# The last chunk's tail in two parts of two tiles each, with a PSUM bank for every layer of each part

**Profiler page.** How to read it: one execution, slowest core, us unless ns; L and a number is a source line. 1 busy time by engine, 2 the same in 40 slices (tenths; PEclk the granted TensorE clock), 3 DMA queues, 4 the chain that set the end, 5 groups by cost and what they waited for, 6 DMA issues and landing times.

```text
span 896.5 us, 16023 instructions
## 1 busy us (share of the span) xinstructions
PE 705.6 (79%) x5912; PEld 270.8 (30%) x5912; DVE 712.4 (79%) x1017; ACT 524.6 (59%) x1194; POOL 345.1 (38%) x342
## 2 busy tenths in 40 slices
PE   1767788898999899999998999883666675667664
PEld 0443333333323323322232455531111221221212
DVE  7778877898799999899964264749999989989981
ACT  2522546776777777888888746553333553553543
POOL 9200221111111013010110332001899999999981
PEclk9965879998999999999998999996776977786775
DMA  4352113100100000000000000000000000000000
GB/s 117 80 89 46 52 27 81 25 2 3 37 2 2 2 1 3 1 2 2 2 3 1 1 1 27 27 30 24 0 1 0 1 5 8 1 12 1 1 13 12
DMA packets 20885, 16.71 MB, mean 19 GB/s; under 512 B 3984, under 2 KB 19525, under 8 KB 20805
## 3 DMA queue, kind: packets, MB, share of 16 engines
q1 hardware_dynamic: 20804, 15.67, 8.0%
HBM read 11.01 MB, written 4.46 MB: 17 GB/s over the span
## 4 chain that ended last, share of the span: by engine, by line
PE 37%; DVE 32%; POOL 10%; issue 10%; ACT 6%; DMA 2%; SPq 2%; DVEq 0%; ACTq 0%; POOLq 0%
DVE maxcol L1498 18%; PE bank L781 11%; PE bank L763 6%; POOL arena_v L582 4%; PE bank L744 4%; DVE arena_v L1726 4%; POOL arena_v L554 4%; PE bank L935 3%; ACT probs L1249 2%; DVE xn L1391 2%; DVE arena_v L1587 2%; PE bank L881 2%; DMA arena_k<-split_parts 1%; PE bank L750 1%; ACT bank L1331 1%
## 5 line engine op out<-in xcount | busy, mean ns | idle before, releaser
L1498 DVE TENSOR_REDUCE maxcol<-bank 128x2 f32<-128x1024 f32 (+3 forms) x320 | 323.2, 1060 | 52.8 <-PE bank L750 28.2
L1249 ACT ACTIVATE probs<-bank 128x512 f32<-128x512 f32 (+3 forms) x640 | 300.3, 536 | 89.3 <-PE bank L763 83.1
L539 POOL TENSOR_SCALAR_AFFINE_SELECT probs<-probs 128x256 f32<-128x256 f32 x128 | 52.0, 406 | 413.9 <-ACT probs L1249 413.8
L781 PE MATMUL bank<-probs,arena_v 128*32 128x256 f32 (+3 forms) x2560 | 192.0, 380 | 0.5 <-POOL probs L539 0.5
L935 PE MATMUL bank<-arena_k,sel 32*128 32x512 f32 x512 | 100.3, 839 | 86.2 <-DVE arena_v L1587 81.6
L1726 DVE TENSOR_TENSOR_SCAN arena_v<-bank,carry,arena_v 128x512 f32<-128x512 f32 x128 | 156.9, 1267 | 11.6 <-POOL arena_v L554 10.9
L1331 ACT ACTIVATE bank<-bank,neg_ag 128x512 f32<-128x512 f32 x128 | 79.2, 657 | 128.5 <-PE bank L935 128.5
L582 POOL TENSOR_TENSOR arena_v<-arena_v,c_rep 128x1024 f32<-128x1024 f32 x63 | 148.0, 2350 | 9.1 <-DVE arena_v L1726 4.9
L763 PE MATMUL bank<-arena_q,arena_k 51*128 51x512 bf16 (+3 forms) x640 | 132.9, 368 | 8.8 <-ACT probs L1249 7.2
L744 PE MATMUL bank<-arena_k,arena_q 48*128 48x512 bf16 (+3 forms) x640 | 124.8, 374 | 16.9 <-DVE maxcol L1498 13.3
L554 POOL TENSOR_SCALAR arena_v<-arena_v 128x1024 f32<-128x1024 f32 x64 | 66.9, 1045 | 54.9 <-DVE arena_v L1587 49.7
(11 more groups left out here) (225 smaller groups left out, 686.1 us busy)
## 6 DMA issues: line engine op xcount, KB each, us to landing
split_parts<-parts SPq DMA_DIRECT2D x8, 384.0 KB, 3.5
arena_q<-split_parts SPq DMA_DIRECT2D x48, 64.0 KB
arena_k<-split_parts SPq DMA_DIRECT2D x48, 64.0 KB
x<-in_L_attn_x SPq DMA_DIRECT2D x4, 256.0 KB, 3.1
arena_q<-maxT SPq DMA_DIRECT2D x64, 3.0 KB
parts<-bc_rows SPq DMA_DIRECT2D x4, 256.0 KB
c_rep<-bc_rows SPq DMA_DIRECT2D x4, 256.0 KB
out_x<-x SPq DMA_DIRECT2D x4, 256.0 KB, 2.3
```

What stands on the lines that cost most here:

```text
L781: ins = mm(pv_ps[32 * n:32 * n + 32, lo:hi], vaug[:, j, 4 * quad + n, :], probs[:, s % 3, n, lo:hi], start=(j == 0 and part == 0), stop=(j ...
L1249: f(probs[:, s_ % 3, n, q0:CW], st_bank[(4 * s_ + n) % 3][:, q0:CW], ACT.Exp, scale=DK ** -0.5).then_inc(exp_done, 1)
L1498: v.tensor_reduce(maxcol[:, w_ % 2, i, 2 * m:2 * m + 2, g], job_banks("piece", gp)[:, :, 0:w], AX.X, ALU.max).then_inc(scores_max, 1)
```

**Timings so far.**

- device time, median of 3 runs: 897.77 us (895.92 to 900.79)
- the profiled execution's own time: 898.26 us
- its span in the trace: 896.5 us
- PE busy: 705.6 us (79%)
- DVE busy: 712.4 us (79%)
- ACT busy: 524.6 us (59%)
- POOL busy: 345.1 us (38%)
- mean granted clock of TensorE: 0.866 of full speed
- last scan on DVE ends: 871.92 us
- last addition on DVE ends: 893.81 us
- store of the last chunk issued: 893.84 us

**Task.**

```python
x = x + _layernorm(attn(_layernorm(x), ...))
x = x + _layernorm(ffn(_layernorm(x), ...))
x = x + _layernorm(mamba(_layernorm(x), ...))
x = x + _layernorm(linear(_layernorm(x), ...))
return x

# end of mamba: hs are the states of the scan, (b, l, 256, 16)
y = jnp.einsum('bldn,bln->bld', hs, Cmat)
y = jnp.clip(y + xc * D_param, -50.0, 50.0)
y = y * _silu(z_path)
return jnp.einsum('bld,ed->ble', y, W_out)

# linear
lilora_weight = up_aux @ (lora_up @ (lora_down @ down_aux))
base = jnp.einsum('bsi,oi->bso', hidden_states, W) + b
delta = jnp.einsum('bsi,oi->bso', hidden_states, lilora_weight)
return base + ALPHA * delta
```

**Modification.** For the last chunk alone: the sums over the states of the last two pairs are taken pair by pair, the first as soon as POOL has weighed it. Clip and gate on DVE go over two parts of 256 columns (two tiles), and so does everything behind them. Each layer of each part has a bank of its own: the output projection banks 0 and 1, the transposes banks 2 and 3, the linear layer banks 4 and 5. The matmul with the bias stands between the first and the second half of the output projection, as two of 256 columns. The normalised tiles and the copy of their transposes are made on DVE and no longer on ACT. The store is in two halves.

```diff
@@ -212,6 +212,16 @@
 
         def bmax_bank(c):
             return bank[1] if c < CHUNKS - 1 else bank[6]
+
+        LAST, PART = CHUNKS - 1, TPC // 2
+
+        def part_tiles(g):
+
+            return [(i, TPC * LAST + i) for i in range(PART * g, PART * (g + 1))]
+
+        def part_bank(k, g):
+
+            return bank[2 * k + g]
 
         def decay_bank(m):
             return bank[2 + m % 4]
@@ -265,7 +275,7 @@
             sem(n) for n in ("delta_ps", "dxc_in", "decay_done", "bu_done", "h_done", "hc_done", "hc_used"))
         y_done, yout_ps, fin_ps, stored = (sem(n) for n in ("y_done", "yout_ps", "fin_ps", "stored"))
         clip_done, carry_set, carry_done, y_sum, y_clip = (sem(n) for n in ("clip_done", "carry_set", "carry_done", "y_sum", "y_clip"))
-        d_ready = sem("d_ready")
+        d_ready, last_weighed = sem("d_ready"), sem("last_weighed")
         eps_set = sem("eps_set")
         masked = sem("masked")
         w_stat, w_centred, x_centred = sem("w_stat"), sem("w_centred"), sem("x_centred")
@@ -472,10 +482,14 @@
                     sp.dma_start(dst[:, t], rows.to_broadcast([CPG, NST, CW])).then_inc(bc_in[c], 16)
 
             outr = a["out"][0].rearrange("(i p) e -> p i e", p=P)
-            for c in range(CHUNKS):
+            for c in range(LAST):
                 sp.wait_ge(x4_done, c + 1)
                 sp.dma_start(outr[:, TPC * c:TPC * (c + 1), :], x[:, TPC * c:TPC * (c + 1), :]).then_inc(stored, 16)
-            sp.wait_ge(stored, 16 * CHUNKS)
+            for g in range(2):
+                t = TPC * LAST + PART * g
+                sp.wait_ge(x4_done, LAST + g + 1)
+                sp.dma_start(outr[:, t:t + PART, :], x[:, t:t + PART, :]).then_inc(stored, 16)
+            sp.wait_ge(stored, 16 * (LAST + 2))
 
 
         @block.gpsimd
@@ -598,10 +612,11 @@
                     add_normed(c - 1, 2 * (c - 1) + 1, x3_done)
                 if c and i == ADD7:
                     add_normed(c - 1, 2 * (c - 1) + 2, x4_done)
-            pool.wait_ge(xn_done[3], CHUNKS)
-            for i in range(S // P - TPC, S // P):
-                ins = nc.gpsimd.tensor_scalar(x[:, i, :], x[:, i, :], moments[:, i, 0:1], None, ALU.add)
-            ins.then_inc(x_uncentred, 1)
+            for g in range(2):
+                pool.wait_ge(xn_done[3], LAST + g + 1)
+                for _, n in part_tiles(g):
+                    ins = nc.gpsimd.tensor_scalar(x[:, n, :], x[:, n, :], moments[:, n, 0:1], None, ALU.add)
+                ins.then_inc(x_uncentred, 1)
 
 
         @block.tensor
@@ -1058,11 +1073,46 @@
                     last_transpose(c - 1)
                 if c and i == FIN_AT:
                     last_linear(c - 1)
-            sum_states(Q - 2)
-
-            out_projection(CHUNKS - 1)
-            last_transpose(CHUNKS - 1)
-            last_linear(CHUNKS - 1)
+
+            def last_sums(q):
+                if q < Q - 1:
+                    pe.wait_ge(hc_done, Q - 1)
+                else:
+                    pe.wait_ge(last_weighed, 1)
+                for m in range(2 * q, 2 * q + 2):
+                    _, _, blk, sub = group_of(m)
+                    mm(y_ps[32 * blk:32 * blk + 32, :], gather[:, sub, :], hc_ring[m // 2 % NHC][:, m % 2, :],
+                       start=False, stop=True, tile_position=(0, 32 * blk),
+                       skip_group_check=True).then_inc(hc_used, 1)
+
+            def last_projection(hf, tiles):
+                for i, n in tiles:
+                    ins = mm(part_bank(0, i // PART)[:, P * i:P * (i + 1)], sz[:, hf, P * n:P * (n + 1)], woutT[:, hf, :],
+                             start=(i % PART == 0 and hf == 0), stop=(hf == HALVES - 1), skip_group_check=True)
+                return ins
+
+            last_sums(Q - 2)
+            last_sums(Q - 1)
+            pe.wait_ge(y_done, 2 * LAST + 1)
+            last_projection(0, part_tiles(0) + part_tiles(1))
+            for g in range(2):
+                mm(part_bank(2, g)[:, CW // 2 * g:CW // 2 * (g + 1)], ones[0:1, :],
+                   b_l[:, :].rearrange("p (a e) -> p a e", a=1).to_broadcast([1, PART, D]), start=True, stop=True)
+            for g in range(2):
+                pe.wait_ge(y_done, 2 * LAST + g + 2)
+                last_projection(1, part_tiles(g)).then_inc(yout_ps, 1)
+            for g in range(2):
+                pe.wait_ge(xn_done[3], LAST + g + 1)
+                for i, _ in part_tiles(g):
+                    ins = tr(part_bank(1, g)[:, P * i:P * (i + 1)], xn[:, LAST % 2, i, :], ident[:, :])
+                ins.then_inc(xT_ps[3], 1)
+            for g in range(2):
+                pe.wait_ge(xT_done[3], LAST + g + 1)
+                for i, _ in part_tiles(g):
+                    ins = mm(part_bank(2, g)[:, P * i:P * (i + 1)], xTc[LAST][:, P * i:P * (i + 1)], wlT[:, :],
+                             start=False, stop=True, skip_group_check=True)
+                ins.then_inc(fin_ps, 1)
+
 
 
         @block.scalar
@@ -1106,8 +1156,6 @@
                     square_tiles(5, c, tail_tile)
                 if i == NORM5:
                     square_rstd(5, c)
-                    if c == CHUNKS - 1:
-                        return
                     if c:
                         act.wait_ge(x4_done, c)
                     for t in range(TPC):
@@ -1357,8 +1403,29 @@
                     finish_on_act(c - 1, i)
                 if c < CHUNKS - 1:
                     keep_last(q)
-            for i in range(SQUARE5, NORM7 + 1):
-                finish_on_act(CHUNKS - 1, i)
+            def last_rstd(k, g, tile_of):
+
+                for i, n in part_tiles(g):
+                    s = TILES * (k - 5) + n
+                    ins = f(nrm[:, 1, i, :], tile_of(i, n), ACT.Square, accum_out=squares[:, s:s + 1])
+                ins.then_inc(squared[k], 1)
+                n = part_tiles(g)[0][1]
+                s, t = TILES * (k - 5) + n, TILES * k + n
+                act.wait_ge(squared[k], LAST + g + 1)
+                f(lnvar[:, t:t + PART], squares[:, s:s + PART], ACT.Ln, bias=eps_col[:, 0:1],
+                  scale=1.0 / D).then_inc(lnvar_of[k], 1)
+                act.wait_ge(lnvar_of[k], LAST + g + 1)
+                f(rstd[:, t:t + PART], lnvar[:, t:t + PART], ACT.Exp, scale=-0.5).then_inc(rstd_of[k], 1)
+
+            for g in range(2):
+                act.wait_ge(yout_ps, LAST + g + 1)
+                last_rstd(5, g, lambda i, n: part_bank(0, g)[:, P * i:P * (i + 1)])
+            for g in range(2):
+                act.wait_ge(x3_done, LAST + g + 1)
+                last_rstd(6, g, lambda i, n: x[:, n, :])
+            for g in range(2):
+                act.wait_ge(fin_ps, LAST + g + 1)
+                last_rstd(7, g, lambda i, n: part_bank(2, g)[:, P * i:P * (i + 1)])
 
 
         @block.vector
@@ -1681,29 +1748,49 @@
             def start_of(m):
                 return carry[:, m % GROUPS:m % GROUPS + 1]
 
-            def last_clip():
+            def last_gate():
                 dve.wait_ge(hc_used, GROUPS * CHUNKS)
-                v.tensor_scalar(y_b, y_ps, 50.0, -50.0, ALU.min, ALU.max).then_inc(y_clip, 1)
-
-            def last_gate():
-                now = sz[:, 1, CW * (CHUNKS - 1):]
-                dve.wait_ge(y_clip, 2 * CHUNKS)
-                v.tensor_tensor(now, y_b, now, ALU.mult).then_inc(y_done, 1)
+                for g in range(2):
+                    t = slice(CW // 2 * g, CW // 2 * (g + 1))
+                    now = sz[:, 1, CW * LAST + t.start:CW * LAST + t.stop]
+                    v.tensor_scalar(y_b[:, t], y_ps[:, t], 50.0, -50.0, ALU.min, ALU.max).then_inc(y_clip, 1)
+                    dve.wait_ge(y_clip, 2 * LAST + 1 + g + 1)
+                    v.tensor_tensor(now, y_b[:, t], now, ALU.mult).then_inc(y_done, 1)
 
             def last_weigh():
                 q = Q - 1
                 dve.wait_ge(h_done, 2 * Q)
                 dve.wait_ge(hc_used, 2 * (q - NHC + 1))
                 c_of_t = c_rep[:, S - CW:].rearrange("p (a t) -> p a t", a=1).to_broadcast([P, 2, CW])
-                v.tensor_tensor(hc_ring[q % NHC], h_ring[q % NH], c_of_t, ALU.mult).then_inc(hc_done, 1)
-
-            def last_add(k, done):
-                for i in range(TPC):
-                    n = TILES * k + S // P - TPC + i
-                    xs = x[:, S // P - TPC + i, :]
-                    ins = v.scalar_tensor_tensor(xs, tail_ps[:, P * i:P * (i + 1)], rstd[:, n:n + 1], xs,
+                v.tensor_tensor(hc_ring[q % NHC], h_ring[q % NH], c_of_t, ALU.mult).then_inc(last_weighed, 1)
+
+            def last_add(k, g, src, done):
+                for i, n in part_tiles(g):
+                    r = TILES * k + n
+                    ins = v.scalar_tensor_tensor(x[:, n, :], src[:, P * i:P * (i + 1)], rstd[:, r:r + 1], x[:, n, :],
                                                  ALU.mult, ALU.add)
                 ins.then_inc(done, 1)
+
+            def last_chunk():
+
+                last_gate()
```

(25 more changed lines are left out.)

**Effect.** The edit saved 0.51% of the run time.

The changed kernel takes 895.55 us (median of 20 runs, 888.49 to 900.17), the kernel before 898.76 us in runs beside it (median of 20, 894.43 to 903.56). The ratio is 0.9949 with a 95% interval of 0.9926 to 0.9972: 4.6 us less by that ratio, with an interval from 2.5 to 6.7 us (the two medians differ by 3.2). The profiled execution took 891.18 us, its span is 889.5 us.

What follows compares the result with a forecast made beforehand. No throughput bound was seen: one engine at a time works after the last sums. The terms summed to 14.4 us after 875.16, 4.2 us less than before, giving 893.5 us, range 891.0 to 896.3.

Steps and rivals of the forecast that it cites:

- Two parts let the engines overlap: Tail after the last sums: PE, ACT and DVE overlap across two parts, ending 14.4 us after 875.16, 4.2 us less.
- The bias product stays on the path: Output projection: the bias product, now ahead of the second half, stays on the path, counted in full at 2.07 us.
- the pair sums were counted as nothing: Last sums: pair by pair gains nothing, as one pair fills only two column blocks and may last as long.
- GpSimd beside VectorE's scaling: Tail: GpSimd's additions now run beside VectorE's scaling, named as acting against the gain, without a size.
- The smaller last store: End of the kernel: the last store is half as large, named as favouring the gain, without a size.
- The way to the slower side: Tail: no stage overlaps; three more Ln and Exp pairs (0.59 each), second sums (1.94); 901.5 us; slower by over 0.5%: 0.05.

**Why the prediction was right in its time and missed TensorE's clock.**

**The main cause of the outcome.** The kernel got faster by 4.6 us (2.5 to 6.7) because the serial tail of the last chunk, from the last scan to the last addition, went from 21.9 to 15.8 us in the trace. With the two parts merged into one and all else kept, that tail took 19.1 us, so the overlap of the parts is worth 3.3 of the 6.1 us, the largest share. The pair sums put alone into the kernel before gave 1.0. The step between these two kernels is the remaining 1.85 (20.93 to 19.08): the bias product out of its place behind the transposes, where it had cost 2.07, and the scaling on VectorE, 0.89 for four tiles where ScalarE took 1.28, less 0.1 for the copy on VectorE and 0.5 that the bias now costs ahead of the second half. The shares depend on the order: with the sums in one go again and all else as changed, the tail took 2.4 us more.

**Two parts let the engines overlap: right, and the size too, with two small misses that cancel.** The forecast had 9.6 us from the first squares to the last addition; it was 9.67, and 14.94 before. It had counted 1.15 for squares, Ln and Exp of a part; the first part took 1.18 (876.96 to 878.14), the second 1.08. ScalarE became the common limit of both parts, as the sum assumed. But the squares, Ln and Exp ahead of the linear layer took 2.30 for both parts (879.22 to 881.52), forecast 2.5. And from the second scaling to the first part's output of the linear layer it was 1.62 us (882.08 to 883.70), forecast 1.40: the forecast had the first part's copy on VectorE there (0.35, an estimate) and its four linear instructions (1.05), while in the trace the second part's transposes stand ahead of them on TensorE (0.69, then 0.88).

**The bias product stays on the path at up to 2.07 us: right in place, wrong in size.** It lies on the chain between the two halves of the projection, but took 1.06, at full clock.

**The failed step: the pair sums were counted as nothing.** The forecast took the last two pairs' sums, done pair by pair, to bring nothing, since one pair fills two column blocks and may take as long as two pairs on four; and it kept the projection at the pace of the trace before, 1.84 us for eight instructions, where the clock was 0.50 for nearly all of it. For the sums by themselves that held: pair by pair they took 3.25 us and not 1.94, though they started 1.4 us sooner, and the first clip came only 0.16 us sooner after the last scan than with the sums in one go. What was missed is what the early start does to TensorE. With the sums in one go and all else as changed, the granted clock was 0.50 through the whole projection, in two executions out of two; with the pairs it was 0.50 in the sums and 1.00 from about their end through the projection, in two out of two, and also in the one-part kernel and in the kernel before with pair sums. The first part's output had been forecast 4.8 us after the sums and came after 2.9 (874.06 to 876.93): 1.16 for the first half of the projection, forecast 1.84, 1.06 for the bias, forecast 2.07, and 0.66 for the second half, forecast 0.92. Of the 2.4 us between the tails of 18.2 and 15.8 us, 2.2 are this clock. With the sums left in one go, two matmuls that nobody reads in place of the early sums brought the fast projection back (tail 16.35 us in place of 18.2), so TensorE's work there is the cause, and not the order of the sums. The Trainium skill says in "TensorE: Matmul & The Clock Gate", What's actually happening, that "the default state is throttled, and activity releases the throttle." These traces agree, with the limit told in the last section.

**GpSimd beside VectorE's scaling: it did not hurt.** The scaling took 0.48 us for the first two tiles, ahead of GpSimd's additions, and 0.52 for the other two, beside them; the four additions took 2.40 us, 2.36 before.

**The smaller last store: no gain.** 2.9 us from the last addition to the end, 2.7 before.

**The way to the slower side, no overlap at all and a second round of sums:** the parts did overlap. The second round of sums did come (3.25 us in place of 1.94), but its earlier start hid it.

**The time.** The forecast was 893.5 us, a gain of 4.2; measured were 895.55 and a gain of 4.6 by the ratio, 3.2 between the medians. That these lie so close is partly luck. The tail and the store together gained 5.9 us in the trace, 1.7 more than forecast, and the measured interval holds both figures. Of the 2.05 us by which the measured median is above the forecast, 1.0 is that the kernel before stood at 898.76 us in these runs and not at 897.77.

**What to carry to other kernels.**

At the end of a kernel, where one engine at a time works on the last tiles, cutting them into two parts pays although small fixed steps double: here Ln and Exp were paid six times and not three, and 3.3 us came out. Ahead of a serial run of matmuls look at the granted clock of that very stretch and at what PE does just before: work moved into its idle time can be worth more by the clock than by itself (2.2 us against 0.16 here). Then look for the wait that the faster step uncovers: with the pair sums alone in the kernel before, PE stood idle 0.3 us for the gate of all 512 columns, a gap that the bias product fills in the changed kernel.

**What the runs showed of the hardware.**

**Unbroken work alone did not raise the clock.** With the sums in one go PE has matmuls in the trace from 870.49 us to 878.44 without a break, 8 us, and the granted clock was 0.50 in every stretch of it; in the changed kernel it rose as the sums ended. In the kernel before, also with the sums in one go but with no bias product within the projection, it was 0.50 from 877.00 to 878.50 and 0.95 from 878.50 to 880.00, so it rose some 5.4 us after the sums began (873.22), when the projection was all but over. Why it stayed down in the other is open: no run here tells the kind of the work (sums, projection, bias with one row) from its place in time.

**The start of the kernel has two lengths, 7 us apart, which is likely part of the scatter.** In six of the eight traces PE's first transposes start at about 17.5 us, in two (the one-part kernel and the kernel before with pair sums) at about 24.5, and these two also have their last scan 4.6 to 8.8 us later than in the six. VectorE's first four scalings (`xn`, 128x128) end only when a long memset of GpSimd ends. The timeline of the changed kernel, and then of the one-part kernel:

```profile
10.25 6.95 POOL L524 MEMSET arena_k<- 32x8192 f32 x1
...
17.49 1.08 PE L629 MATMUL bank<-ident,xn 128*128 128x128 f32 x4 [17.49 <-DVE xn L1458]
```

```profile
10.27 7.04 POOL L525 MEMSET arena_k<- 32x8192 f32 x1
17.37 6.96 POOL L527 MEMSET arena_k<- 32x8192 f32 x1
...
24.55 1.09 PE L630 MATMUL bank<-ident,xn 128*128 128x128 f32 x4 [24.55 <-DVE xn L1459]
```

In the first the scalings began at 9.67 us, 0.6 ahead of the memset, and the fourth ended as the memset did; in the second they began at 10.14 and the fourth ended behind the next memset. One such scaling took 0.31 us when it began ahead of the memset and up to 7.03 beside one. The Trainium skill says in "SBUF — State Buffer", Who interferes with whom, that `tensor_scalar` on VectorE can run in a mode with two ports, and that in this mode it and a GpSimd instruction shut each other out for the whole instruction, whichever comes first. The trace agrees with the wait, 7.03 us beside a memset of 6.95 to 7.04; in which mode the scalings ran, no run shows. In the tail no such wait is seen: the scalings of 128x128 took 0.28 to 0.31 us each, also beside GpSimd's additions of 0.6 us. The late start came with two different tails, the kernel before with pair sums and the changed one in one part. It is likely one reason for the wide intervals of the totals: the 20 times of the changed kernel have a gap between 891.18 and 894.27 us, with eight of them below it.
